# Weighted sums of an attention in four pieces over four slots of the loop

**Profiler page.** One profiled execution on the slowest core, in us unless ns is written; L12 is line 12 of the kernel. 1 busy time (PEld: TensorE's weight loads), 2 busy tenths in 40 slices (PEclk: granted clock), 3 DMA queues, 4 the chain that ended last, 5 costly groups with the idle time before them and its releaser, 6 DMA issues.

```text
span 1865.5 us, 66422 instructions
## 1 busy us (share of the span) xinstructions
PE 1606.9 (86%) x28545; PEld 905.1 (49%) x28545; DVE 1392.1 (75%) x3287; ACT 1153.2 (62%) x2046; POOL 369.5 (20%) x407
## 2 busy tenths in 40 slices
PE   2899998899866789898989889898989889888886
PEld 1233333233333355555656556566565656565553
DVE  6878889987678767776776858687777777767834
ACT  2157776677842376775666666767767667666732
POOL 2000000000011223232231313232313233222111
PEclk7569999999987699999999999999999999999988
DMA  8022102000004342425233333334233434342000
GB/s 168 13 53 83 41 3 53 2 3 12 17 11 128 104 113 56 112 55 150 55 110 69 114 79 92 80 106 95 77 90 92 114 76 103 93 107 49 6 7 17
DMA packets 153754, 130.79 MB, mean 70 GB/s; under 512 B 65029, under 2 KB 149445, under 8 KB 151445
## 3 DMA queue, kind: packets, MB, share of 16 engines
q1 hardware_dynamic: 136181, 125.75, 27.4%
q10 hardware_dynamic: 17280, 0.79, 0.6%
HBM read 79.25 MB, written 45.88 MB: 67 GB/s over the span
## 4 chain that ended last, share of the span: by engine, by line
PE 39%; DVE 11%; ACT 6%; issue 6%; DMA 2%; ACTq 1%; SPq 1%; POOL 0%; DVEq 0%
PE pB L679 8%; PE pO L694 7%; PE pA L659 6%; PE pG L628 5%; PE pG L638 5%; DVE mx L948 3%; ACT PB L804 3%; DMA QS<-mt 2%; DVE bst L479 1%; PE pG L572 1%; PE pG L514 1%; ACTq L1090 1%; PE pG L579 1%; ACT HT L717 1%; PE pA L1229 1%
## 5 line engine op out<-in xcount | busy, mean ns | idle before, releaser
L804 ACT ACTIVATE PB<-pB 128x512 f32<-128x512 f32 (+1 forms) x1496 | 832.1, 594 | 410.9 <-PE pB L679 373.0
L948 DVE TENSOR_REDUCE mx<-pA 128x1 f32<-128x512 f32 (+3 forms) x1000 | 645.0, 671 | 194.5 <-PE pA L659 192.0
L679 PE MATMUL pB<-QS,KS 85*32 85x256 bf16 (+3 forms) x11264 | 609.9, 284 | 60.0 <-ACT PB L804 35.6
L659 PE MATMUL pA<-KS,QS 82*32 82x256 bf16 (+2 forms) x8384 | 548.0, 312 | 83.5 <-DVE mx L948 33.8
L694 PE MATMUL pO<-PB,VD 128*32 128x128 f32 (+3 forms) x5632 | 465.9, 399 | 9.3 <-issue 6.2
L679 PEld LDWEIGHTS pB<-QS,KS 85*32 85x32 bf16 x11264 | 262.4, 96 | 346.4 <-ACT PB L804 239.7
L659 PEld LDWEIGHTS pA<-KS,QS 82*32 82x32 bf16 x8384 | 217.4, 98 | 289.8 <-DVE mx L948 113.1
L502 POOL TENSOR_TENSOR rstd<-vareps,mhalf 128x4 f32<-128x4 f32 x68 | 69.9, 1027 | 1003.0 <-DVE vareps L488 1001.9
L948 DVE TENSOR_REDUCE mxb<-pA 128x1 f32<-128x512 f32 x304 | 207.0, 681 | 10.9 <-PE pA L659 10.9
L694 PEld LDWEIGHTS pO<-PB,VD 128*32 128x32 f32 x5632 | 168.5, 112 | 43.2 <-issue 11.3
L628 PE MATMUL pG<-HT,wL 128*128 128x512 f32 x192 | 99.7, 646 | 33.0 <-ACT HT L717 30.7
(11 more groups left out here) (195 smaller groups left out, 1534.9 us busy)
## 6 DMA issues: line engine op xcount, KB each, us to landing
scq<-PQ SPq DMA_DIRECT2D x84, 384.0 KB, 3.5
QS<-scq SPq DMA_DIRECT2D x56, 576.0 KB
KS<-sck SPq DMA_DIRECT2D x84, 384.0 KB
sck<-PK SPq DMA_DIRECT2D x28, 384.0 KB, 4.4
wL<-in_wL SPq DMA_DIRECT2D x6, 576.0 KB, 5.0
QS<-mt SPq DMA_DIRECT2D x168, 8.0 KB, 2.5
rE<-in_rE SPq DMA_DIRECT2D x7, 256.0 KB, 11.7
emr<-sce SPq DMA_DIRECT2D x96, 4.0 KB, 1.7
```

The lines of the kernel that those rows point to most:

```text
L659: ins = pe.matmul(pA[QT * hd:QT * (hd + 1), a.a_bank(half, n), at:at + width], QS[0:R_A, r // NR, head, r % NR * QT:(r % NR + 1) * QT], ro ...
L679: ins = pe.matmul(pB[32 * i:32 * (i + 1), a.b_bank(h, v), at:at + width], KS[0:R_B, head, k0:k0 + 32], allowed(QS[0:R_B, x, head, :], 3, k ...
L804: act.activation(PB[:, pos_, 0:st.cols], pB[:, a.b_bank(h, v), 0:st.cols], ACT.Exp).then_inc(a.b_exped, 1)
L948: v.tensor_reduce(dst[:, gs[0]:gs[-1] + 1, tl[0]:tl[-1] + 1:step], pA[:, a.a_bank(half, n), 0:len(gs) * len(tl) * st.width] .rearrange("p ...
```

**Starting point.**

| what | us |
|---|---|
| runs | 1864.85, 1875.08, 1877.22 |
| median | 1875.08 |
| profiled execution | 1867.36 |
| its span | 1865.5 |
| first attention, weighted sums first and last | 117.9, 531.1 |
| busy, whole span: PE / DVE / ACT | 1606.9 / 1392.1 / 1153.2 |

**Computes.**

```python
def _L0_attn_ref(x, w_qkv, w_proj, b_proj):         # x: (2, 1024, 128), 16 heads of 8
    qkv = einsum('bnc,cd->bnd', x, w_qkv)           # split in q, k, v
    attn = softmax(einsum('bhnd,bhmd->bhnm', q * 8 ** -0.5, k))
    out = einsum('bhnm,bhmd->bhnd', attn, v)        # the weighted sums
    return einsum('bnc,cd->bnd', out, w_proj) + b_proj
...
x = x + L0_attn(layernorm(x))                       # 1st attention: dense, the one that is changed
x = x + L0_ffn(layernorm(x))                        # gated layer, quantized in blocks of 16
x = x + L1_attn(layernorm(x))                       # six layers with attention under a fractal mask
x = x + L1_ffn(layernorm(x))
```

**Patch.** In the dense attention `pieces` is 4: each bundle has four entries in the table, in its old slot and in the three after it, and each entry has a quarter of the queries of all four matmuls. The wait for the exponentials, and that for the free bank, stand in front of the first piece, `start` is set in the first piece of key tile 0 alone, and `av_done` is raised after the fourth. In the sparse attention `pieces` is 1 and nothing changes.

```diff
@@ -205,8 +205,10 @@
         self.a_at = {at: i for i, at in enumerate(A_SLOTS if sparse else range(self.na))}
         self.b_at = {self.lead + i: i for i in range(self.nb)}
         self.av_at = {}
+        self.pieces = 1 if sparse else NQ
         for i, (_, last, _) in enumerate(self.bundles):
-            self.av_at.setdefault(self.lead + last + lag, []).append(i)
+            for piece in range(self.pieces):
+                self.av_at.setdefault(self.lead + last + lag + piece, []).append((i, piece))
         longer = self.nb % (PBUF - 1)
         rounds = [PBUF - 1] * (self.nb // (PBUF - 1) - longer) + [PBUF] * longer
         self.places = [i for n in rounds for i in range(n)]
@@ -681,21 +683,25 @@
                                             start=True, stop=True, tile_position=(0, 32 * i), skip_group_check=True)
                     ins.then_inc(a.b_scored, 1)
                 for h, bundles in a.in_slot(half, u, a.av_at):
-                    for i in bundles:
+                    for i, piece in bundles:
                         k, last, parts = a.bundles[i]
                         x = k % 2
-                        if i == 0:
+                        if i == 0 and piece == 0:
                             h.wait(pe, a.v_placed, a.placings, a.placings)
-                        if i == 0 or a.bundles[i - 1][0] != k:
+                        if piece == 0 and (i == 0 or a.bundles[i - 1][0] != k):
                             h.wait(pe, a.o_evac, k + 1 - OBANKS, UNITS)
-                        h.wait(pe, a.b_exped, last + 1, a.nb)
+                        if piece == 0:
+                            h.wait(pe, a.b_exped, last + 1, a.nb)
                         for kt, j, bank, at, width in parts:
                             col = h.b * (NK * VT + 32 - PW) + (kt * (H // 2) + NJ * (k // 2) + j) * PW
-                            ins = pe.matmul(allowed(pO[32 * j:32 * j + 32, k % OBANKS, :], 3, kt & 7 if a.sparse else 0),
-                                            VD[:, col:col + 32], PB[:, a.ring(bank)[0], at:at + width],
-                                            start=(kt == 0), stop=(i + 1 == a.av_end[k]), tile_position=(0, 32 * j),
+                            cut = slice(piece * width // a.pieces, (piece + 1) * width // a.pieces)
+                            out = pO[32 * j:32 * j + 32, k % OBANKS, :]
+                            ins = pe.matmul(allowed(out, 3, kt & 7) if a.sparse else out[:, cut],
+                                            VD[:, col:col + 32], PB[:, a.ring(bank)[0], at + cut.start:at + cut.stop],
+                                            start=(kt == 0 and piece == 0), stop=(i + 1 == a.av_end[k]), tile_position=(0, 32 * j),
                                             skip_group_check=True)
-                        ins.then_inc(a.av_done, 1)
+                        if piece + 1 == a.pieces:
+                            ins.then_inc(a.av_done, 1)
                 for h, name in a.jobs_in(half, u, "pe"):
                     pe_job(pe, a, h, name, ready)
```

**Forecast.** Bound: TensorE's work plus a stall on ScalarE made by the lumped weighted sums. Terms 13.5 + 4.1 + 5.7 + 2.8 = 26 us less, set between 1841 and the runs' middle 1871 less that: 1844 us, 8 in 10 for 1826 to 1866.

**After the run.** The kernel now needs 1.2% less time.

The changed kernel takes 1851.12 us, median of 18 runs (1843.70 to 1871.66), the kernel before 1875.85 us in 18 runs beside it (1856.39 to 1894.43). The ratio is 0.988 with a 95% interval of 0.9857 to 0.9904: 22.5 us less, 18 to 27. The profiled execution shown here was a long one, 1871.66 us with a span of 1869.8; its first attention is 2.5 and 5.3 us longer than in two later profiles, and what it lost lies mostly behind. So only that stage is read from it.

The account below looks back on a forecast made before the run.

Parts of the forecast that it names:

- clean, 55 periods: Undisturbed four-slot periods of the first attention: each falls from 2.89 to 2.645 us, 13.5 us gained in all.
- unit changes, 20 periods: Four stretches where one unit gives way to the next, five periods each: 4.1 us gained (2.5 to 5).
- with other work, 31 periods: Stretch of 110.7 us where VectorE also works for the next layers: 5.7 us gained (3.9 to 7.6).
- tail, 18 periods: End of the first attention, only B steps and weighted sums: seven periods gain 0.4 us each, 2.8 us (0 to 8).
- The period: Four slots of the first attention, each A, B and a 0.22 us piece: 2.64 to 2.65 us, before 2.89.
- The copy: Copy of a unit's sums out of the one bank: next first sums about 0.4 us late, 0.2 us charged per change.
- maxima's chain: VectorE's 1.44 us chain ending a unit's maxima: TensorE runs dry about 0.63 us, against 0.70 before; counted even.
- The ring: Exponential buffers, freed three slots later with no cover left: a piece one slot later would stall ScalarE.
- Absorbed: Rival, chance 0.1: the stall only changes its place, period near 2.85 us, 1868 us in all.
- it doesn't do what it says: Rival, chance 0.02: pieces still run as one lump behind a wait, nothing moves, 1871 us.
- Slower: Rival, chance 0.05: the pieces' weight loads aren't hidden, a piece costs 0.44 us, period 3.5 us, 1940 us in all.
- Half of it: Rival, chance 0.2: clean stretches gain, but VectorE, the quantized layer and unit changes take some back; 16 us less, 1855 us.

Follow-up runs that it names:

- the two repeats: The changed kernel with four pieces, unedited, timed twice more against the kernel before: ratios 0.9918 and 0.9889.
- bare slots side by side: Against the changed kernel: two pieces of 256 queries in the first and second of the four slots, the other two without a piece; ratio 0.996 to the kernel before.
- small loads: Changed kernel, but query and key loads for the first two units of the dense attention's second half fetch one row each; one execution, 1846.74 us.
- the first repeat: The changed kernel with four pieces timed again without an edit, against the kernel before: ratio 0.9918 (0.9889 to 0.9946).
- two pieces: Against the changed kernel: two pieces of 256 queries in every second slot; ratio 0.9859 to the kernel before, and 0.9857 (1845.79 us) on another chip.

**Why the prediction was right.**

The forecast was 26 us less, measured are 22.5 (18 to 27); by the ratios of the two repeats it is 15 and 21. Terms, from the starts of exponentials in each profile (us, all stretches of a kind together; the first profile of four pieces is the long execution):

| term | before, two profiles | four pieces, three profiles | gained | predicted |
|---|---|---|---|---|
| clean, 55 periods | 159.1, 159.0 | 148.9, 147.0, 149.0 | 10.1 to 12.1 | 13.5 |
| unit changes, 20 periods | 68.2, 68.2 | 63.0, 63.0, 63.1 | 5.1 to 5.2 | 4.1 |
| with other work, 31 periods | 105.2, 106.3 | 105.3, 101.9, 102.6 | 0 to 4.4 | 5.7 |
| tail, 18 periods | 70.7, 70.8 | 68.9, 68.9, 68.9 | 1.9 | 2.8 |
| sum | 403.2, 404.3 | 386.0, 380.7, 383.5 | 17.2 to 23.6 | 26.1 |

- **The period.** Predicted 2.64 to 2.65, measured 2.63 to 2.65. The piece's 0.22 us, taken from the second attention, was exact, and the cause was right: with the lump kept whole nothing was gained, with bare slots side by side four fifths of the period's gain were lost.
- **The clean stretches** gained less than the term by 1.4 to 3.4 us. The feed of instructions is what the prediction priced at nothing beyond 0.02 us a bundle. Without the standstill (small loads) the five stretches took 145.1 us, 14.0 less than before, which is the term and a little more.
- **Unit changes.** The copy was charged 0.2 us per change, and the first sums are indeed 0.50 us late for 0.27. Yet a change gained 1.3 us on average, more than five clean periods (1.22). Period by period it took 3.59, 2.97, 3.18, 3.70 and 3.03 us before and takes 3.37, 2.63, 3.38, 3.09 and 2.63 now: the third is 0.20 longer, and the last two are 0.61 and 0.40 shorter. Before, B's loads behind the copy still waited 0.54 and 0.67 us for exponentials (at 217.85 and 218.65 us); now B steps follow at 209.25 and 209.90, without such a wait. So the later sums were seen rightly, and that gain wasn't counted. The period with the maxima's chain takes 3.38, 0.74 over a clean one, where it was 0.70 before and the prediction had 0.63; it took them as even, which is near.
- **The periods with other work.** 5.7 was too much by 1.3 to 3.1 us in the two later profiles (2.6 to 4.4 gained, about the lower bound of 3.9). By the starts of exponentials only 10 of the 31 periods took 2.83 to 2.89 us before, where the prediction had some 16 of that length; and the 110.7 us in which it put them hold 32. That accounts for less than 1 us of the miss, and the rest is open. In the first profile, in whose 105.3 us the granted clock was 0.94 on average (0.98 before), nothing was gained.
- **The tail.** The undisturbed period fell to 2.21 us as said, but the quantized layer's chain took part of it back.
- **The ring.** "A piece one slot later would stall ScalarE" was right: 36.1 us of waits. The longer period, 2.72 for 2.64 us, costs a third of what the spreading gives in a clean one.
- **The rivals.** "Absorbed" and "it doesn't do what it says" fell with the period. "Slower" fell with the 0.22 us. The rule of the Trainium skill, page "TensorE: Matmul & The Clock Gate", section "Back-to-back issue gap", of some 81 ns a matmul at 128 columns, doesn't hold here, with four column tiles side by side: eight took 0.22 us, 0.028 each. "Half of it" (16 us) is near the 15 us of the first repeat's ratio, but its reasons were not what the profiles show: the stage gained 20 to 24 us in them, less only in the long execution.

The predicted time, 1844 us, is 7 below the median. Some 5 of these are the middle of the runs before, put at 1871 where 18 runs have 1875.85, the rest the size of the gain. The time thus came out near for a cause that was right, with terms of the sum off in both directions (unit changes 1 us too low, the other three 1 to 3 too high).

**What to carry to other kernels.**

Where an in-order engine feeds another through two banks, look at the distance between its feeding steps: it must nowhere be shorter than the other engine's step for longer than the banks cover. A large piece of work that can be cut at little cost belongs between the feeding steps, and cut no finer than that needs: two pieces gave at least as much as four with a third of the added instructions. Before cutting a matmul, look in the same trace for its small form, with its neighbours; here it priced the period to the hundredth of a microsecond.

**What the runs showed of the hardware.**

- Instructions come over the same 16 DMA engines as data (q8 beside q1 in the views above). While the load of keys and queries held 70% of them for 10 us (148 GB/s), no instruction packet started, and TensorE, at some 49 matmuls and weight loads per us, stopped for about 2 us. At 37 per us (two pieces) it didn't, at that place. Another transfer, at 99.8% of them, held no instruction packet up long enough for a stop, so the busy share alone doesn't say when it happens.
- The stop was followed by some 3.4 us at the lower level of the clock in the first profile of four pieces (stop from 215.60 to 217.75) and in the last (211.75 to 213.84), and by none in the second (214.68 to 216.60).
- Four float32 matmuls side by side in column tiles, with their weight loads, take 0.11 us until the next four at 128 columns (eight in 0.22 us) and 0.055 us at 64 (sixteen in 0.22 us).
